# Three attention stages of a fused decoder: VectorE adds bias and ramp of the first one's operands, keys of the second are projected a stage early, and the first operands of the third come in another order

## The chip, the cores and the metric
One Trainium2 chip, all 8 of its cores. Each core runs the same program on one sequence of 512 tokens of 128 features, with no exchange between cores. The metric is the device time in microseconds of the slowest core. The kernel before took 513.68 us (median of three runs, 512.0 to 514.08).

## The reference
Four layers, each an attention and a feed-forward part, each followed by x = layernorm(x + part(x)). The three attentions with a softmax are what the change touches (16 heads of 8 features):

```python
# first (A0): causal, with a decay over the distance
Q, K, V = split_heads(x @ Wq.T + bq), split_heads(x @ Wk.T + bk), split_heads(x @ Wv.T + bv)
scores = einsum('bhid,bhjd->bhij', Q, K) / sqrt(hd) - (t_i - t_j)      # -inf where j > i
out = softmax(scores) @ V; out = out @ Wo.T + bo
# third layer (A2): keys and values come from two inputs of their own, not from x
q, k, v = relu(x @ Wq.T + bq), relu(keys @ Wk.T + bk), relu(values @ Wv.T + bv)
# fourth layer (A3): low-rank corrections on q and v, folded into the weights beforehand
q = q + ((q @ a_q) @ b_q) * 2;  v = v + ((v @ a_v) @ b_v) * 2
```

The other parts are a gated mixture of 12 experts (M0), a linear attention (L1) with its GELU block (F1), a block with ternary weights (T1), a mixture of 8 experts (M2) and a spectral product (F3).

## The kernel before
The program is a row of stages, A0, M0, L1, F1, T1, A2, M2, A3, F3. Each stage is a block in which the five engines run instruction lists written out by hand and wait on semaphores; a new block begins when all engines have ended the last one. Between two stages stands a "seam" (class Seam): VectorE takes the statistics of the layernorm, GpSimd the root, TensorE turns the normed tiles, ScalarE takes the first half of the turned activations (in the old block) and VectorE the second (in the new one).

attention_stage (from L551) serves A0, A2 and A3. Queries and keys of four heads form a group g (NG = 4 groups). An operand tile has 128 rows, 32 for each head, in which a number is held in three parts (high, low, and again), one row for the running maximum and, in A0, two rows for the decay. So each operand is made in steps: project(n) multiplies by the weights into a PSUM bank (L838); in A0 a second product of two rows adds the decay's ramp in the same bank (L844); ScalarE rounds the result with its bias into `high` (take_high, L684); lower(n) subtracts the rounded part on TensorE for the low rows (L855); ScalarE writes bank plus bias as the operand (take_operand, L698). In A2 ScalarE takes a relu into `whole` (L672) and rounds it into `high` (L676), and VectorE (L1067, first two operands) or GpSimd (L786 and L790, the other six) puts both together. The eight operands come in the order key, query of group 0, key, query of group 1, and so on. They pass through a ring of five PSUM banks. GpSimd copies each head's 32 rows of keys into a zeroed tile Kone (L798); for group 0 of A0 and A3, ScalarE copies two heads (L695) and VectorE two (L1079).

Then, for each of 64 pieces n (a group g, a block u of 128 tokens and a head hh): rows(n) is a product of scores by rows (L891, in A0 followed by the mask, L894), VectorE takes its negated maximum over the row (maximum, L1108); turn_max(b) turns a batch of maxima (L912), VectorE adds them to the queries (take_max, L1118); columns(n) is the product of scores again, turned and with the maximum subtracted (L930, in A0 with the mask, L933); ScalarE takes exp (L734) into a tile PT; weigh(k) multiplies four heads of PT by the values (L949); copy_out, turn_out and scale_out carry a finished group away (L721, L962, L1124 and L1128). A batch of maxima is 16 pieces in A0 and 8 in A2 and A3. rows(n) waits until the maximum three pieces back is taken, columns(n) for the exp three back. TensorE's list interleaves them: while operands are projected, three rows per projection in A0 and two in A2 and A3, then from columns(0) on one or two rows per columns. In A0 there are two tiles PT, and weigh(k-1) stands after the third columns product of unit k.

In T1 TensorE ends with lora.fold_weights (L513 to L517), whose results ScalarE scales (scale_mixed, L536 to L541) ahead of its half of the seam (L322). GpSimd starts A2 with its fills (L756 to L758) and a copy of the residual (L767). In A2 TensorE's seam has three filler products (L159).

## Time and profile before

| | us |
|---|---|
| median of three runs | 513.68 |
| the profiled execution's own time | 513.98 |
| its span (core 7, the slowest) | 512.4 |
| spans of the eight cores | 505.7 to 512.4 |
| TensorE busy | 467.9 (91%) |
| VectorE busy | 296.6 (58%) |
| ScalarE busy | 236.1 (46%) |
| GpSimd busy | 136.1 (27%) |

Times in the trace are microseconds from the span's start, on core 7. There A0 runs from 9.4 to about 90, A2 from about 310 to 387, A3 from about 424 to 500. A busy TensorE need not be one that works at its peak: its instructions are pipelined, and its granted clock may be the lower of two levels.

### The profile page before, as it was taken

The numbers are of one execution on the slowest core, as the hardware profiler recorded it, in microseconds if no ns is written. First come the engines' busy times: TensorE is split into PE (matmuls) and PEld (weight loads), VectorE is DVE, ScalarE is ACT, GpSimd is POOL, SyncE is SP. The second block draws the span as 40 slices with busy tenths as digits, with TensorE's granted clock in tenths as the row PEclk, the third lists the DMA queues.
The fourth block names the chain that finished last, engine by engine and source line by source line (L and its number), as shares of the span: only waits on it lengthen the run. The fifth ranks groups of instructions, "written<-read, shape, count | busy, mean of one in ns | idle before, by whom it ended". The sixth has DMA issues, their size and how long they took to land. (4 is left out here: it accounts for less than half of the span.)

```text
span 512.4 us, 9908 instructions; the slowest of 8 cores (505.7 to 512.4 us)
## 1 busy us (share of the span) xinstructions
PE 467.9 (91%) x2818; PEld 335.9 (66%) x2818; DVE 296.6 (58%) x725; ACT 236.1 (46%) x459; POOL 136.1 (27%) x156
## 2 busy tenths in 40 slices
PE   3989997999999988999998997899998998899984
PEld 1456654788888865999986873555536974555542
DVE  3366641474544474777625674988814454988715
ACT  1545555232232326556451355567672426566750
POOL 7162000364428213000002135887001005300002
PEclk9989999899999997999998878989998999999997
DMA  4400000332334202000001904100000000000000
GB/s 112 119 2 3 1 0 3 89 105 86 93 111 126 69 1 62 2 1 2 1 1 23 158 13 125 43 1 1 2 1 0 2 2 0 3 1 1 1 2 20
DMA packets 21993, 17.78 MB, mean 35 GB/s; under 512 B 5523, under 2 KB 18340, under 8 KB 21942
## 3 DMA queue, kind: packets, MB, share of 16 engines
q1 hardware_dynamic: 21078, 16.36, 12.6%
q10 hardware_dynamic: 864, 0.79, 0.6%
q8 instruction: 26, 0.43, 0.3%
q14 instruction: 25, 0.20, 0.1%
HBM read 16.88 MB, written 0.26 MB: 33 GB/s over the span
## 5 line engine op out<-in xcount | busy, mean ns | idle before, releaser
L1108 DVE TENSOR_REDUCE A_negmax<-A_psR 128x1 fp32r<-128x512 f32 (+3 forms) x192 | 110.2, 617 | 26.5 <-PE A_psR L894 17.6
L734 ACT ACTIVATE A_PT<-A_psC 128x512 f32<-128x512 f32 (+3 forms) x177 | 88.6, 548 | 54.0 <-PE A_psC L930 30.9
L269 POOL TENSOR_TENSOR g_rstd<-g_spread,g_minus_half 128x2 f32<-128x2 f32 (+1 forms) x18 | 13.3, 739 | 286.8 <-DVE g_spread L221 268.6
L891 PE MATMUL A_psR<-g_Kone,A_Qop 128*128 128x512 f32 (+3 forms) x192 | 79.1, 430 | 3.8 <-DVE A_negmax L1108 1.4
L891 PEld LDWEIGHTS A_psR<-g_Kone,A_Qop 128*128 128x128 f32 x192 | 37.3, 196 | 39.4 <-issue 37.1
L1393 ACT ACTIVATE M_gate<-M_psg,gated_weights_M_b 128x512 f32<-128x512 f32 x36 | 24.8, 689 | 57.6 <-PE M_psg L166 57.5
L930 PE MATMUL A_psC<-A_Qmax,g_Kone 128*128 128x512 f32 x120 | 48.7, 418 | 1.7 <-ACT A_whole L672 1.5
L1638 DVE SCALAR_TENSOR_TENSOR M_act<-M_psa,gated_weights_M_b,M_gate 128x512 f32<-128x512 f32 x36 | 27.0, 750 | 39.9 <-PE M_psY L1462 35.8
L949 PE MATMUL g_psX<-A_PT,A_VA 128*32 128x512 f32 (+3 forms) x384 | 46.0, 551 | 3.0 <-ACT A_PT L734 2.7
L1462 PEld LDWEIGHTS M_psY<-gated_weights_M_W,M_act 128*128 128x128 f32 x264 | 34.5, 191 | 2.9
L1462 PE MATMUL M_psY<-gated_weights_M_W,M_act 128*128 128x128 f32 x264 | 34.7, 274 | 0.0
L798 POOL CAST g_Kone<-A_Kop 32x512 fp32r<-32x512 f32 x40 | 24.8, 620 | 27.2 <-ACT A_Kop L698 20.1
L930 PEld LDWEIGHTS A_psC<-A_Qmax,g_Kone 128*128 128x128 f32 x120 | 22.7, 193 | 12.4 <-issue 9.9
L1602 DVE SCALAR_TENSOR_TENSOR g_X<-M_psY,M_w,g_X 128x128 f32<-128x128 f32 x76 | 21.4, 343 | 10.1 <-PE M_psY L1462 9.6
L930 PE MATMUL A_psC<-A_Qop,g_Kone 128*128 128x512 f32 (+3 forms) x57 | 22.5, 408 | 0.0
L1245 POOL TENSOR_TENSOR gated_weights_M_W_low<-gated_weights_M_raw,gated_weights_M_W_high 128x768 fp32r<-128x768 f32 x12 | 22.0, 1836 | 1.7 <-POOL gated_weights_M_W_high L1242 0.2
L1990 DVE SCALAR_TENSOR_TENSOR L_Q<-L_ex,L_re 64x512 f32<-64x512 f32 x16 | 11.0, 686 | 14.1 <-ACT L_re L1918 13.8
L1242 POOL CAST gated_weights_M_W_high<-gated_weights_M_raw 128x768 fp32r<-128x768 f32 x12 | 9.9, 825 | 33.2 <-DMA gated_weights_M_raw<-L_ffn_We 33.2
L949 PEld LDWEIGHTS g_psX<-A_PT,A_VA 128*32 128x32 f32 x384 | 7.8, 107 | 16.5 <-issue 15.7
L159 PE MATMUL g_psX<-g_masks,g_identb 128*128 128x256 bf16 x102 | 17.1, 293 | 0.7 <-POOL g_rstd L269 0.3
L1844 PE MATMUL L_psN<-L_VA,L_AT 128*128 128x65 f32 x128 | 17.1, 266 | 0.6 <-ACT L_S L1937 0.6
L164 PE MATMUL M_psa<-g_xT_low,gated_weights_M_W_high 128*128 128x512 f32 x36 | 17.3, 480 | 0.0
(432 smaller groups left out, 990.6 us busy)
## 6 DMA issues: line engine op xcount, KB each, us to landing
gated_weights_M_raw<-L_ffn_We SPq DMA_DIRECT2D x12, 384.0 KB, 3.8
gated_weights_M_W<-L_ffn_We SPq DMA_DIRECT2D x12, 192.0 KB, 4.3
A_raw_weights<-L_ffn_w SPq DMA_DIRECT2D x2, 512.0 KB, 6.9
experts_weights_M_W<-L_ffn_w SPq DMA_DIRECT2D x8, 128.0 KB, 4.9
M_raw_weights<-L_attn_Wq SPq DMA_DIRECT2D x1, 512.0 KB, 6.3
M_raw_weights<-L_attn_Wk SPq DMA_DIRECT2D x1, 512.0 KB, 7.0
M_raw_weights<-L_attn_Wv SPq DMA_DIRECT2D x1, 512.0 KB, 4.0
eed_forward_weights_L_Wo<-L_attn_Wo SPq DMA_DIRECT2D x1, 512.0 KB, 4.8
```

Of the source, the lines that this page charges most:

```text
L164: pe.matmul(out, left[0], right[1], start=start, stop=False, skip_group_check=True)
L734: act.activation(PT[k % PTS][:, hh, 0:N], column_bank(n)[:, 0:N], ACT.Exp).then_inc(exped, 1)
L798: pool.tensor_copy(Kone[g][block(hh), hh, :], Kop[g][block(hh), :]).then_inc(keys_by_pool, 1)
L891: mm = pe.matmul(out[:, 0:N], Qop[g][:, tokens(u)], Kone[g][:, hh, 0:N], start=True, stop=not causal, skip_group_check=True)
L930: mm = pe.matmul(out[:, 0:N], Kone[g][:, hh, tokens(u)], queries(n)[:, lo:T], start=True, stop=not causal, skip_group_check=True)
L949: mm = pe.matmul(psO[block(hh), lo:T], VA[:, u, GH * g + hh, :], PT[k % PTS][:, hh, 0:T - lo], start=(u == 0), stop=(u == NT - 1), tile_po ...
L1108: dve.tensor_reduce(negmax[b % 2][:, u, BLOCK * hh:BLOCK * hh + 1], psR[n % BANKS][:, 0:N], AX.X, ALU.max, negate=True).then_inc(maxed, 1)
L1245: pool.tensor_tensor(low, raw, high.bitcast(F32), ALU.subtract).then_inc(self.cut_low, 1)
L1393: act.activation(gate[n % 2][:], psg[n % 2][:], ACT.Gelu, bias=bias)\
L1462: mm = pe.matmul(out_of(x, t), act_[n % RING][:, t * P:(t + 1) * P], weights.second(x)[:, c, :], start=(c == 0 and t == 0), stop=(c == C_ ...
L1602: return dve.scalar_tensor_tensor(out=acc[:, t, :], in0=out_of(x, t), scalar=w[:, t, e:e + 1], in1=acc[:, t, :], op0=ALU.mult, op1=ALU.add)
L1638: dve.scalar_tensor_tensor(out=act_[n % RING][:], in0=psa[n % 2][:], scalar=bias, in1=gate[n % 2][:], op0=ALU.add, op1=ALU.mult)\
```

## The change
In A0, TensorE adds the ramp only for the first operand (key, group 0). For the others the two ramps (key's and query's) are produced once, in two PSUM banks, and ScalarE copies them into two SBUF tiles ahead of its first take_high. VectorE then makes operands 1 to 7 itself: add_ramp(n) adds the bank, the bias and the ramp tile in one scalar_tensor_tensor. add_ramp(1) stands ahead of take_values, add_ramp(2) to (7) ahead of the maxima 0, 3, 6, 9, 12 and 15. ScalarE's take_operand(1) to (7) go. A third tile PT is added; weigh(k-2) stands after the first columns product of unit k, so that two weighs follow the last columns; copy_out, turn_out and scale_out move two pieces later.

For A2 the keys of groups 0 and 1 are projected at the end of T1 (project_keys), ScalarE takes them there (take_keys) and GpSimd splits them as its first work in A2. A2's ring has six tiles instead of eight, of which VectorE makes the queries of groups 0 and 1. Three rows per projection instead of two; turn_max(0) right after rows(10); the values' product after columns(1). Only the first of the folds for A3 stays in T1; the rest (fold_rest) is done in A2 between rows(10) and rows(11), and ScalarE scales it there at the start (scale_queries) and after the operands (scale_rest). The three filler products go. GpSimd's copy of the residual comes last.

In A3 ScalarE copies three heads' keys of group 0 and VectorE one, and VectorE instead of ScalarE makes the query of group 0; rows(0) and rows(1) stand ahead of lower(2) and wait only for the first head's key, that query and, as before in order, TensorE's own list.

```diff
@@ AttentionWeights
+    def project_keys(self, pe, ps):
+        pe.wait_ge(self.loaded, self.all_loaded)
+        for g in range(self.AHEAD):
+            pe.matmul(ps[g][:], self.Wk[:, g, :], self.kT[:], start=True, stop=True).then_inc(self.keys_projected, 1)
+    def take_keys(self, act, ps):
+        act.wait_ge(self.made, 3)
+        for g in range(self.AHEAD):
+            act.wait_ge(self.keys_projected, g + 1)
+            act.activation(self.key_whole[g][:], ps[g][:], ACT.Relu, bias=self.kbias[:, g:g + 1])\
+               .then_inc(self.keys_whole, 1)
+            act.wait_ge(self.keys_whole, g + 1)
+            act.activation(self.key_high[g][:], self.key_whole[g][:], ACT.Copy).then_inc(self.keys_high, 1)
...
@@ attention_stage
-        PTS = 4 if halved else 2
+        PTS = 4 if halved else 3
...
-        tiles = [(g, s) for g in range(NG) for s in range(2)]
+        tiles = [(g, s) for g in range(NG) for s in range(2) if s or not crossed or g >= wts.AHEAD]
...
+                if causal:
+                    for i in range(2):
+                        act.wait_ge(ramps_made, i + 1)
+                        act.activation(ramps[i][:], psR[i][:], ACT.Copy).then_inc(ramps_kept, 1)
...
-                    if n:
+                    if wts.mixed and n == 2:
+                        act.wait_ge(keys_by_vector, 2)
+                    elif n and not (causal and n > 1):
                         take_operand(n - 1)
...
-                    if causal:
-                        if n == 0:
-                            pe.wait_ge(G.ramps_in, 32)
+                    if causal and n == 0:
+                        pe.wait_ge(G.ramps_in, 32)
                         mm = pe.matmul(bank(n)[:], G.ramp_rows[:, side, :], G.ramp[:, side, :], start=False, stop=True,
                                        skip_group_check=True)
+                        for i in range(2):
+                            pe.matmul(psR[i][:], G.ramp_rows[:, i, :], G.ramp[:, i, :], start=True, stop=True)\
+                              .then_inc(ramps_made, 1)
...
+                    if wts.mixed and n == 3:
+                        rows(0)
+                        rows(1)
+                        done = 2
...
-                        for _ in range(min(3 if causal else 2, (FIRST if halved else NT * GH) - done)):
+                        for _ in range(min(2 if wts.mixed else 3, (FIRST if halved else NT * GH) - done)):
                             rows(done)
+                            if crossed and done == BATCH + 2:
+                                turn_max(0)
+                                pe.wait_ge(whole_ready, 3)
+                                lora.fold_rest(pe, FOLD)
                             done += 1
...
+                    if crossed and n == 1:
+                        values()
...
-                    if not halved and hh == 2 and n > GH:
-                        weigh(g * NT + u - 1)
+                    if not halved and hh == 0 and g * NT + u > 1:
+                        weigh(g * NT + u - 2)
...
+                def add_ramp(n):
+                    g, s = tiles[n]
+                    _, bias, ops, side = sides[s]
+                    dve.wait_ge(lowered, n + 1)
+                    dve.wait_ge(ramps_kept, 2)
+                    dve.wait_ge(op_ready, n)
+                    dve.scalar_tensor_tensor(out=ops[g][:], in0=bank(n)[:], scalar=bias[:, g:g + 1], in1=ramps[side][:],
+                                             op0=ALU.add, op1=ALU.add).then_inc(op_ready, 1)
...
+                    if causal and n % 3 == 0 and n // 3 + 2 < NB:
+                        add_ramp(n // 3 + 2)
```

## Rows read from the trace of the kernel before

**Rows 1.** The page's first line and its part 1, busy us of each engine.
```profile
span 512.4 us, 9908 instructions; the slowest of 8 cores (505.7 to 512.4 us)
...
PE 467.9 (91%) x2818; PEld 335.9 (66%) x2818; DVE 296.6 (58%) x725; ACT 236.1 (46%) x459; POOL 136.1 (27%) x156
```
**Rows 2.** Windows: stretch, length, busy us by engine (instructions), granted clock, DMA.
```profile
20.40:33.30 12.90, 12.02 (x54) 5.93 (x53) 6.88 (x17) 7.02 (x11) 6.52 (x11) 1.00 0.00 1
...
36.00:37.00 1.00, 1.00 (x6) 0.60 (x5) 0.43 (x2) 0.60 (x1) 1.00 (x2) 0.50 0.00 0
...
350.00:360.00 10.00, 10.00 (x60) 5.60 (x58) 8.46 (x15) 6.30 (x12) 5.76 (x3) 1.00 0.00 1
```
**Rows 3.** Timeline, head of A0: start, duration, engine, line, form, idle before and releaser.
```profile
11.42 0.60 PE L844 MATMUL A_psC<-g_ramp,g_ramp_rows 2*128 2x512 bf16 x1
...
12.12 0.69 ACT L684 ACTIVATE A_high<-A_psC,arly_weights_decay_kbias 128x512 fp32r<-128x512 f32 x1 [6.93 <-PE A_psC L844]
...
14.49 0.80 PE L855 MATMUL A_psC<-A_high,g_low_rows 128*128 128x512 f32 x1
...
20.74 0.22 PE L891 MATMUL A_psR<-g_Kone,A_Qop 128*128 128x128 f32 x1
...
22.25 0.39 PE L844 MATMUL g_psX<-g_ramp,g_ramp_rows 2*128 2x512 bf16 x1
...
22.57 0.50 PE L855 MATMUL g_psX<-A_high,g_low_rows 128*128 128x512 f32 x1
...
33.29 0.63 PE L912 MATMUL g_psX<-g_ident_r,A_negmax 128*128 128x128 f32 x4
```
**Rows 4.** Groups by line: xcount, busy us, mean ns of one, idle before.
```profile
L1638 DVE SCALAR_TENSOR_TENSOR M_act<-M_psa,gated_weights_M_b,M_gate 128x512 f32<-128x512 f32 x36 | 27.0, 750 | 39.9 <-PE M_psY L1462 35.8
...
L798 POOL CAST g_Kone<-A_Kop 32x512 fp32r<-32x512 f32 x40 | 24.8, 620 | 27.2 <-ACT A_Kop L698 20.1
...
L786 POOL TENSOR_SCALAR A_high<-A_high,e_weights_cross_low_mask 128x512 f32<-128x512 f32 x6 | 9.4, 1562 | 1.5 <-POOL g_Kone L798 1.2 <-POOL A_Qop L790 0.3
...
L721 ACT ACTIVATE A_Osb<-g_psX 128x512 f32<-128x512 f32 x9 | 5.4, 597 | 2.2 <-PE g_psX L949 2.2
```
**Rows 5.** Timeline, tail of A0.
```profile
78.38 1.07 PE L949 MATMUL g_psX<-A_PT,A_VA 128*32 128x512 f32 x8 [0.69 <-ACT A_PT L734]
...
84.29 0.43 PE L949 MATMUL g_psX<-A_PT,A_VA 128*32 128x128 f32 x8 [0.52 <-ACT A_PT L734]
```
**Rows 6.** Timeline, end of T1 and start of A2.
```profile
306.12 1.02 PE L513 MATMUL fold<-late_weights_lora_mix_q,late_weights_lora_wqT 128*128 128x512 f32 x2
...
309.61 0.64 ACT L322 ACTIVATE g_xT_whole<-g_psX 128x256 f32<-128x256 f32 x1
...
310.52 0.99 POOL L756 MEMSET A_negmax<- 128x512 f32 x2 [1.21 <-POOLq L2242]
```
**Rows 7.** Timeline, head of A2.
```profile
312.11 2.05 PE L838 MATMUL A_psC<-middle_weights_cross_kT,middle_weights_cross_Wk 128*128 128x512 f32 x2 [0.64 <-DVE g_xT_whole L338]
...
318.20 0.94 PE L891 MATMUL A_psR<-g_Kone,A_Qop 128*128 128x512 f32 x2 [0.79 <-DVE A_Qop L1067]
...
326.41 0.40 PE L930 MATMUL A_psC<-A_Qmax,g_Kone 128*128 128x512 f32 x1
...
330.47 0.47 PE L930 MATMUL A_psC<-A_Qmax,g_Kone 128*128 128x512 f32 x1 [1.50 <-ACT A_whole L672]
330.60 0.68 DVE L1108 TENSOR_REDUCE A_negmax<-A_psR 128x1 fp32r<-128x512 f32 x1
...
337.85 1.06 PE L949 MATMUL g_psX<-A_PT,A_VA 128*32 128x512 f32 x8
```
**Rows 8.** Timeline, head of A3.
```profile
431.08 0.71 PE L891 MATMUL A_psR<-g_Kone,A_Qop 128*128 128x512 f32 x2 [0.22 <-ACT A_Qop L698]
...
444.04 1.87 DVE L1108 TENSOR_REDUCE A_negmax<-A_psR 128x1 fp32r<-128x512 f32 x3
...
450.29 1.07 PE L949 MATMUL g_psX<-A_PT,A_VA 128*32 128x512 f32 x8
```

More of the change, by code:

```diff
@@ L584, in attention_stage @@
         rden = m.sb("rden", [P, NT, GH, 1])
-        psR, psC = ([m.ps(f"ps{n}{i}", [P, T]) for i in range(BANKS)] for n in "RC")
+        if causal:
+            ramps = [m.sb(f"ramp{i}", [P, T]) for i in range(2)]
+            ramps_made, ramps_kept = m.sem("ramps_made"), m.sem("ramps_kept")
+        psR = [m.ps(f"psR{i}", [P, T]) for i in range(BANKS - len(psF))] + list(psF)
+        psC = [m.ps(f"psC{i}", [P, T]) for i in range(BANKS)]
         psT, psO = G.psX
@@ L709, in _ @@
                             take_whole(n)
+                        else:
+                            lora.scale_rest(act, FOLD)
                         continue
@@ L725, in _ @@
                     k = g * NT + u
-                    if g and n % (NT * GH) == (6 if halved else GH):
+                    if g and n % (NT * GH) == 6:
                         copy_out(g - 1)
@@ L766, in _, with fill_maxima, fill_values @@
-                if crossed:
-                    pool.tensor_tensor(x, xs[:], xs[:], ALU.add).then_inc(x_kept, 1)
-                else:
+                def fill_maxima():
+                    for tile in negmax:
+                        last = pool.memset(tile[:].bitcast(F32), 0.0)
+                    if crossed:
+                        last.then_inc(filled, 1)
+                def fill_values():
+                    pool.memset(VA[:, :, :, HD:HD + 1], 1.0)
+                    pool.memset(VA[:, :, :, HD + 1:BLOCK], 0.0).then_inc(filled, 1)
@@ new lines, in make_operand, with copy_keys @@
+                def make_operand(n):
+                    g, s = tiles[n]
+                    pool.wait_ge(high_ready, n + 1)
+                    pool.wait_ge(op_ready, n)
+                    split(n + wts.AHEAD - 2, high[n % TAKEN][:], whole[n % TAKEN][:], sides[s][2][g][:], sides[s][3], op_ready)
+                def copy_keys(g):
+                    for hh in range(GH):
+                        pool.tensor_copy(Kone[g][block(hh), hh, :], Kop[g][block(hh), :]).then_inc(keys_by_pool, 1)
+                        pool.wait_ge(keys_by_pool, GH * (g - (not crossed)) + hh + 1)
@@ new lines, in _ @@
+                if crossed:
+                    fill_maxima()
+                    early_operand(0)
+                    copy_keys(0)
+                    early_operand(1)
+                    copy_keys(1)
+                    fill_values()
+                    for n in range(2, NB):
+                        make_operand(n)
+                        g, s = tiles[n]
+                        if s == 0:
+                            pool.wait_ge(op_ready, n + 1)
+                            copy_keys(g)
+                    pool.tensor_tensor(G.X[:], xs[:], xs[:], ALU.add).then_inc(x_kept, 1)
+                else:
+                    fill_maxima()
+                    fill_values()
+                    if opening:
+                        for tile in Kone[1:]:
+                            pool.memset(tile[:].bitcast(F32), 0.0).then_inc(filled, 1)
+                        pool.wait_ge(filled, NG)
@@ L889, in rows @@
                         pe.wait_ge(maxed, n - BANKS + 1)
+                    elif causal:
+                        pe.wait_ge(ramps_kept, 2)
+                    elif lora and n == 1:
+                        pe.wait_ge(lora.made, 5)
                     out = psR[n % BANKS]
@@ L1077, in _ @@
                     dve.wait_ge(lowered, 1)
-                    for hh in range(GH // 2, GH):
+                    for hh in (1,) if wts.mixed else range(GH // 2, GH):
                         last = dve.tensor_scalar(Kone[0][block(hh), hh, :], psC[0][block(hh), :],
@@ L1129, in scale_out @@
                        .then_inc(out_scaled, 1)
-                if not halved:
+                if causal:
+                    add_ramp(1)
                     take_values()
@@ L1146, in _ @@
                         take_max(g - 1)
-                    if i == (6 if halved else 12) and g >= 2:
+                    if i == (6 if halved else 14) and g >= 2:
                         scale_out(g - 2)
@@ L2322, in _ @@
                 output_of(3)
+                geluted.wait(pe)
+                cross.project_keys(pe, psH)
                 lora.fold_weights(pe, psF)
```

123 lines of the change are left out of this document (69 added, 54 removed).

## The prediction, made before the changed kernel was run

> **What bounds the kernel now.** I began with the page: TensorE is busy 91% of the span, VectorE 58% [rows 1]. That share mixes stages, so next came the windows. In the middle of an attention stage TensorE is busy all of ten microseconds while VectorE is busy 8.5 [rows 2]: TensorE sets the pace there, and VectorE has little room. Nothing in the change takes work out of that middle. The change touches heads and tails of stages, so I read the timeline there for what each instruction waited for. In the head of A0 (20.4 to 33.3) TensorE is busy 12.0 of 12.9 us, VectorE 6.9 and ScalarE 7.0 [rows 2]: TensorE is the bound, and it is here that ramps are added. At A0's end it waits twice for an exp, 0.69 and 0.52 us [rows 5]. In A2 one wait stands out, 1.50 us for ScalarE's `whole` at 330.47 [rows 7]: the list has ScalarE take tile 7 only when a `whole` buffer is free, and the one it needs waits for GpSimd, which works through 1.56 us masks and four copies of 0.62 us per key tile [rows 4]. In A3's head rows(0) waits for ScalarE's query operand [rows 8].
>
> **A0, head.** Removed from TensorE: seven ramp products. At the slower early pace one takes 0.60 us, later 0.39, and the instruction behind it starts 0.32 us after it [rows 3]. Added: two ramp products in the slow early part, and two ScalarE copies of 0.60 us [rows 4] ahead of the first take_high. The first take_high began at 12.12, right behind the ramp's end [rows 3]. Now two more ramps (0.43 us apart, the slow pace of 512 columns, half of the 0.85 between the passes of a projection) and two copies stand before it: it begins near 13.75 and ends near 14.45. lower(0) stood at 14.49 behind the second projection [rows 3], so this costs nothing; that projection, which starts two ramps later but has no ramp of its own behind it, is the cover. If it were gone the price would be 1.6 us. After that two ramps at about 0.5 and one at 0.32 are missing, less what TensorE gave for the added ones: rows(0) moves from 20.74 [rows 3] to about 20.0, a gain of 0.75. rows(0) also needs add_ramp(1) and then the values from VectorE; both are ready near 19.9, so this gain is not larger.
>
> From there TensorE saves 0.32 us [rows 3] in each of five turns, 1.6 us: by its own list turn_max(0), at 33.29 before [rows 3], could come at 33.29 - 0.75 - 1.6 = 30.9. But VectorE has to have taken sixteen maxima first. It was busy 6.88 us in the stretch [rows 2] and gets six additions of a bank, a bias and a tile. Their price isn't in this stage; the nearest row is the same operation on the same shape, 0.75 us [rows 4], 4.5 us in all. 6.88 + 4.5 = 11.4 us from 19.65 is 31.05 if it never idles. It will: each turn hands on from lower(n) to add_ramp, maxima and back to rows(n), which waits for the maximum three pieces back. A quarter microsecond lost in each of four or five turns gives 32.2. I take that: turn_max(0) **1.1 us earlier**, bounds 2.3 (TensorE's list) and a loss of 2.2 (nothing of the 4.5 us hidden, against the 2.3). ScalarE's seven evictions of 0.69 go at no gain; it has idle time. The first Kone copies of GpSimd start with operand 2 as before.
>
> **A0, weighs.** With a third PT and weigh(k-2) after the first columns product, the exps a weigh needs are older by two pieces: the wait of 0.69 goes. At the end weigh(14) now stands behind the last columns product, while ScalarE makes the last exps, and covers the 0.52 us wait; about 0.1 of it may remain. I count **1.1 us**; bounds 0 and 1.3. The other order of copy_out, turn_out and scale_out moves two pieces with it, at nothing.
>
> **T1 and A2.** In T1 TensorE gets two key projections (1.7 us by the 1.02 that two passes take with their drain [rows 6], of which 0.86 is the pitch) and loses the smaller folds (1.4 us); it had half a microsecond in hand before the seam's turn. ScalarE's four take_keys cost 2.6 us by ScalarE's evictions of 0.69 [rows 3] and 0.60 [rows 4] against five scalings before. They end just before 310.0; the seam's activation stood at 309.61 [rows 6], and the block's end waits for it: 0.4 us later. A2's projections start at about 312.5 instead of 312.11 [rows 7]. As before four of them stand ahead of rows(0), about 5.1 us, two in the slow pace (2.05 for two passes [rows 7]): rows(0) at 317.65 instead of 318.20 [rows 7], the half microsecond being the wait for VectorE's query operand that is gone, as the query is now the first tile. GpSimd has to have the first key by then. It starts at 310.5 with 0.99 of fills [rows 6], the mask is 1.56 and its sum I bound by the same, then 0.62 for a copy [rows 4]: about 315.7, two microseconds in hand. VectorE then takes nine maxima at full pace (three rows per projection, not two), turn_max(0) comes a microsecond earlier, fold_rest (1.4 us) stands behind it but the values' product no longer does: columns(0) at 325.6, before 326.41 [rows 7]. From there VectorE sets the pace: maximum(14) started at 330.60 in A2 and at 444.04 in A3, and the first weigh came 7.25 and 6.25 us later [rows 7, 8]. A3 has neither the ScalarE wait nor the half pace after it, and the new A2, whose six tiles need no late buffer, should look like it: maximum(14) near 329.4, after a short wait for the values' product, and the first weigh near 336.1 instead of 337.85. A gain of **1.7 us** with the 0.4 already in it; bounds 0.4 (only the earlier columns(0), half of it) and 3.
>
> **A3.** VectorE makes the first query while ScalarE copies three keys: rows(0) can go at 430.05 instead of 431.08 [rows 8]. But lower(2) then waits for ScalarE, which has a third copy ahead of take_high(2), until 431.0. Each further turn is full of TensorE's work, so what stays is **0.3 us**; bounds 0 and 1.0.
>
> **Sum.** 1.1 + 1.1 + 1.7 + 0.3 = 4.2 us. The profiled execution took 513.98, 1.6 more than its span of 512.4; 513.98 - 4.2 = 509.8, and as this execution lies 0.3 above the median of the runs, 509.5 for the median. M0 and M2, which follow, shift with the stage ahead.
>
> **Rivals.** (a) TensorE's clock. After the stall at the end of A0's head the granted clock was 0.50 of full, the lower of its two levels (1.2 and 2.4 GHz), at 36 to 37 [rows 2], where TensorE is the bound; it was low for 3.4 us, which cost about 1.7. The change makes TensorE wait more often in that head, from 28 on, and takes the fillers from A2's seam. If the lower level lasts 6 us longer in A0 (+3.0, against 1.1 and 1.1) and all four projections in A2 run at the slow pace (+1.7 instead of -0.5, so 1.7 + 0.4 - 1.2 = +0.9, the late stall being gone), the sum is 3.0 - 2.2 + 0.9 - 0.3 = +1.4: 515.1. It decides where VectorE has less than about 1 us of idle time in A0's head.
> The Trainium skill says, in "TensorE: Matmul & The Clock Gate", Part 1, that the default state of the array is throttled and that activity releases it, which speaks against removing TensorE work and fillers while other engines are waited for. The trace agrees that a stall came before the 0.50 [rows 2].
> (b) The opposite: the shorter head escapes that low stretch and TensorE's list decides: A0 gives 2.3 + 1.7 + 1.1 = 5.1, A2 2.0, A3 0.3: 506.3. (c) The edits do what they say, but the wins fall where something else is late: A0's head is bound by VectorE to about zero gain and A2's first weigh gains only 0.4, so that 1.1 + 0.4 = 1.5 stays: 512.2. The slowest core may also be one on which the clock takes away what the others gain.
>
> **How the numbers follow.** Forecast 0.43 (508 to 511.1), (a) 0.12, (b) 0.18, (c) 0.27. The range runs from 506.0 to 514.2: it leaves out the worse part of (a), and a little of (b). About 0.5% (2.6 us) is what a measurement can tell from no change: faster by over that, below 511.1, is the forecast, (b) and a small part of (c), 0.66. Within it: most of (c) and of (a), 0.28. Slower: (a) with A0's additions unhidden, 0.06.
>
> **What would show it.** In the new profile: ramp products (L844 before) three instead of eight; VectorE's additions near 0.75 us; turn_max(0) of A0 about 32.2 where the first projection is at 9.44; no wait of TensorE for an exp near the end of A0 but one below 0.2; no wait for `whole` in A2, the first weigh 23.6 us after the first projection instead of 25.7; A3's first rows one microsecond, its columns(0) only 0.3 us earlier. The prediction is wrong if the additions cost well over 0.75 us, if the granted clock in A0 after the head is lower for longer than before, or if a new wait on GpSimd's keys appears in A2.

## The result, and the profile after

The changed kernel took **511.07 us** (median; 510.24 to 511.2 in six of eight executions) beside 513.75 for the kernel before in the same series: ratio 0.9951, 95% interval 0.9935 to 0.9968, so 2.5 us or 0.5% faster. The forecast was 509.5 with a range of 506.0 to 514.2. In some executions of any of these kernels the cores of one die, sometimes of both, run a part of the program at a lower clock; ratios leave these out (two of eight for the changed kernel, but five of eight for `x12_fill_seams` below, whose median is therefore above that of before while its ratio is below, and whose trace is of such an execution, with cores 0 to 3 slowed).

The page of the changed kernel, first line and part 1, profiled execution 511.15 us [rows 1]:
```profile
span 509.6 us, 9918 instructions; the slowest of 8 cores (500.5 to 509.6 us)
...
PE 463.9 (91%) x2810; PEld 333.1 (65%) x2810; DVE 300.7 (59%) x732; ACT 233.5 (46%) x454; POOL 136.4 (27%) x156
```
TensorE is busy 4.0 us less (the two traces are of different cores) and its share is still 91%. The page says no more than that. What tells more is to read the same marks on all 8 cores, because the slowest core need not be the same one. I take four starts from the timeline of each core: the first projection of an attention stage, its turn_max(0), its columns(0), and the first product of the residual at its end. In A0 (us, core 0 to 7):

| | turn_max(0) after the first projection, mean | rows(0) to turn_max(0) | columns(0) to the residual, core 0 to 7 |
|---|---|---|---|
| before | 23.60 | 12.55 on every core | 47.78, 47.77, 49.35, 47.75, 47.78, 47.78, 50.48, 49.34 |
| after | 21.71 | 11.79 | 49.67, 49.23, 49.35, 49.82, 49.29, 50.12, 49.22, 50.01 |

So the head's first half is 1.9 us shorter, **and the stretch behind it, in which the change takes nothing away but two waits, is longer on every core**: 1.1 us in the mean, 1.9 where it had been 47.78. Between turn_max(0) and columns(0) another 0.3 us is lost (2.04 us in the mean before, 2.35 after).

The whole of A0 (from seam to seam) went from 84.30 to 83.31 us in the mean of the cores, A2 from 80.02 to 79.14, T1 from 15.18 to 15.45, an A3 at full clock from 79.19 to 78.95. A0 would have gained less but for its end: from the residual's first product to the next seam's first turn it takes 8.57 us in the mean before and 7.92 after. Part of that is a wait of VectorE between two of its own instructions, for the scaling of the last output, which is gone; core 7 before, then core 5 after:
```profile
87.56 0.23 DVE L1157 TENSOR_TENSOR A_O<-A_psR,A_rden 128x64 f32<-128x64 f32 x1 [0.46 <-DVE A_rden L1153]
```
```profile
86.05 0.23 DVE L1292 TENSOR_TENSOR A_O<-A_psR,A_rden 128x64 f32<-128x64 f32 x1
```
It goes with the ramps (8.01 us with the ramps alone); why was not tested.

Windows of A0 in the changed kernel, slowest core (stretch, length, busy us by engine, granted clock, DMA) [rows 2]:
```profile
20.40:32.00 11.60, 9.54 (x48) 5.74 (x46) 10.38 (x24) 2.76 (x4) 7.96 (x15) 1.00 0.01 2
32.00:38.60 6.60, 6.32 (x26) 4.15 (x25) 3.17 (x9) 2.39 (x4) 6.16 (x6) 0.50 0.00 1
```
TensorE, busy 12.02 of 12.90 us in the head before, is busy 9.54 of 11.60 now, and VectorE 10.38: the bound of the head has changed engines. Behind this head come 6.6 us at a granted clock of 0.50, the lower of the two levels (1.2 of 2.4 GHz); before, the slowest core had 3.4. TensorE waited in the head before as well, but less; its two waits on core 7, in the head and just behind it:
```profile
32.81 0.30 PE L891 MATMUL A_psR<-g_Kone,A_Qop 128*128 128x128 f32 x1 [0.77 <-POOL g_Kone L798]
...
35.06 0.36 PE L891 MATMUL A_psR<-g_Kone,A_Qop 128*128 128x256 f32 x1 [0.58 <-DVE A_negmax L1108]
```
Between rows(0) and columns(0) that makes 1.5 us of waiting on every core before, and 2.1 to 2.6 us in the changed kernel.

Timeline of the same core, TensorE in A0's head and then VectorE [rows 3]:
```profile
8.76 2.05 PE L926 MATMUL A_psC<-g_xT_whole,early_weights_decay_Wk 128*128 128x512 f32 x2 [1.00 <-DVE g_xT_whole L338]
10.74 0.60 PE L931 MATMUL A_psC<-g_ramp,g_ramp_rows 2*128 2x512 bf16 x1
11.14 1.06 PE L934 MATMUL A_psR<-g_ramp,g_ramp_rows 2*128 2x512 bf16 x2
...
28.78 0.47 PE L994 MATMUL A_psR<-g_Kone,A_Qop 128*128 128x512 f32 x1 [0.43 <-DVE A_negmax L1240]
...
30.95 0.30 PE L994 MATMUL A_psR<-g_Kone,A_Qop 128*128 128x128 f32 x1 [1.63 <-DVE A_Qop L1212]
...
31.23 0.63 PE L1015 MATMUL g_psX<-g_ident_r,A_negmax 128*128 128x128 f32 x4
```
```profile
27.30 0.74 DVE L1212 SCALAR_TENSOR_TENSOR A_Kop<-A_psC,arly_weights_decay_kbias,A_ramp 128x512 fp32r<-128x512 f32 x1
27.95 1.88 DVE L1240 TENSOR_REDUCE A_negmax<-A_psR 128x1 fp32r<-128x512 f32 x3
29.75 0.74 DVE L1212 SCALAR_TENSOR_TENSOR A_Qop<-A_psC,arly_weights_decay_qbias,A_ramp 128x512 fp32r<-128x512 f32 x1
30.41 0.68 DVE L1240 TENSOR_REDUCE A_negmax<-A_psR 128x1 fp32r<-128x512 f32 x1
```
Three ramp products are left and an addition takes 0.74 us, as priced from [rows 4]. The row to look at is 30.95: TensorE waits 1.63 us ahead of rows(16) for the eighth operand, which VectorE makes at 29.75 behind three maxima and ends at 30.5. From 27.30 on VectorE has no gap.

A0's tail in the changed kernel [rows 5]:
```profile
78.69 1.06 PE L1055 MATMUL g_psX<-A_PT,A_VA 128*32 128x512 f32 x8 [0.53 <-ACT A_Osb L782]
```
Both waits for an exp are gone and one of 0.53 us for ScalarE's copy_out has come.

A2, TensorE's timeline, then two windows [rows 7]:
```profile
309.91 3.75 PE L926 MATMUL A_psC<-g_xT_whole,middle_weights_cross_Wq 128*128 128x512 f32 x4 [0.97 <-DVE g_xT_whole L338]
313.46 1.91 PE L926 MATMUL A_psC<-middle_weights_cross_kT,middle_weights_cross_Wk 128*128 128x512 f32 x2
...
322.02 0.56 PE L1015 MATMUL g_psX<-g_ident_r,A_negmax 128*128 128x128 f32 x4
...
324.04 0.39 PE L1036 MATMUL A_psC<-A_Qmax,g_Kone 128*128 128x512 f32 x1
...
329.22 0.47 PE L994 MATMUL A_psR<-g_Kone,A_Qop 128*128 128x512 f32 x1 [1.02 <-DVE A_negmax L1240]
...
334.65 1.07 PE L1055 MATMUL g_psX<-A_PT,A_VA 128*32 128x512 f32 x8
```
```profile
310.00:312.00 2.00, 2.00 (x3) 0.97 (x4) 0.00 (x0) 0.00 (x0) 1.85 (x2) 0.50 0.07 8
312.00:314.00 2.00, 2.00 (x3) 0.76 (x3) 0.43 (x1) 1.56 (x3) 1.60 (x4) 0.50 0.36 89
314.00:316.00 2.00, 2.00 (x5) 0.76 (x3) 1.04 (x2) 1.61 (x3) 1.62 (x3) 0.69 1.08 378
```
The wait for `whole` is gone. The first weigh comes 24.74 us after the first projection here (25.74 before). Not all of that wait was won: the row of 329.22 shows 1.02 us for VectorE's maximum, which the kernel before doesn't have there. And three projections, six passes, take 5.3 us at half the clock, where before only the first two passes were slow (2.05 us [rows 7]), and turn_max(0) comes 12.1 us after the first projection against 12.4.

### The profile page after: what moved, and what is told of

The parts are those of the page before. It is cut to its first block and busy times, and to the rows that moved or that the text cites. A ratio compares the mean times of both kernels' runs of the same rounds, so it can differ in the third digit from the quotient of the medians.

```text
span 509.6 us, 9918 instructions; the slowest of 8 cores (500.5 to 509.6 us)
## 1 busy us (share of the span) xinstructions
PE 463.9 (91%) x2810; PEld 333.1 (65%) x2810; DVE 300.7 (59%) x732; ACT 233.5 (46%) x454; POOL 136.4 (27%) x156
## 5 line engine op out<-in xcount | busy, mean ns | idle before, releaser
L1240 DVE TENSOR_REDUCE A_negmax<-A_psR 128x1 fp32r<-128x512 f32 (+3 forms) x150 | 84.5, 599 | 20.1 <-PE A_psR L997 13.9
L994 PE MATMUL A_psR<-g_Kone,A_Qop 128*128 128x512 f32 (+3 forms) x150 | 61.9, 428 | 5.3 <-DVE A_negmax L1240 3.1
L994 PEld LDWEIGHTS A_psR<-g_Kone,A_Qop 128*128 128x128 f32 x150 | 29.5, 198 | 34.0 <-issue 32.7
L1036 PE MATMUL A_psC<-A_Qmax,g_Kone 128*128 128x512 f32 x120 | 47.6, 409 | 0.0
L1597 PEld LDWEIGHTS M_psY<-gated_weights_M_W,M_act 128*128 128x128 f32 x264 | 34.5, 191 | 2.9
L1240 DVE TENSOR_REDUCE A_negmax<-fold 128x1 fp32r<-128x512 f32 x42 | 27.2, 682 | 1.2 <-PE fold L994 1.1
L278 PE MATMUL g_psX<-g_ident,g_xs 128*128 128x128 f32 x32 | 8.3, 312 | 11.9 <-DVE g_xs L250 4.5
L994 PE MATMUL fold<-g_Kone,A_Qop 128*128 128x512 f32 x42 | 18.0, 433 | 0.6 <-DVE A_negmax L1240 0.2
```

The lines of the kernel that those rows point to most:

```text
L994: mm = pe.matmul(out[:, 0:N], Qop[g][:, tokens(u)], Kone[g][:, hh, 0:N], start=True, stop=not causal, skip_group_check=True)
L1036: mm = pe.matmul(out[:, 0:N], Kone[g][:, hh, tokens(u)], queries(n)[:, lo:T], start=True, stop=not causal, skip_group_check=True)
L1240: dve.tensor_reduce(negmax[b % 2][:, u, BLOCK * hh:BLOCK * hh + 1], psR[n % BANKS][:, 0:N], AX.X, ALU.max, negate=True).then_inc(maxed, 1)
L1597: mm = pe.matmul(out_of(x, t), act_[n % RING][:, t * P:(t + 1) * P], weights.second(x)[:, c, :], start=(c == 0 and t == 0), stop=(c == C_ ...
```

## The experiments

My theory behind the result (**G**): the head's gain is real, but TensorE idles more in it, the granted clock falls behind it on every core and takes the gain back. The rivals: VectorE ate the gain already in the head; the new order of weigh does it; the seam of A2 is another matter. All ratios are to the kernel before. "A0", "A2" and so on with a time mean the stage from seam to seam, in the mean of the 8 cores of the one profiled execution.

**Undo the ramps** (all else as changed).
```diff
-                if causal and n == 0:
+                if causal:
...
-                    if causal and n % 3 == 0 and n // 3 + 2 < NB:
-                        add_ramp(n // 3 + 2)
```


> The changed kernel with one part undone: A0's operands come again from TensorE's ramp products, one for each of the eight, and ScalarE and VectorE take them as before; weigh, the order of the seam and A3 stay changed. Theory G (what the head gains, the clock takes back): in the changed kernel all 8 cores run about the first 40 us after columns(0) of A0 from a granted clock of 0.50, where only cores 2, 6 and 7 did before. With the products back, rows(0) to turn_max(0) grows from 11.78 to 12.56 us on each core, columns(0) to the last product from about 49.5 back to about 48 us on most cores, and A0 as a whole differs from the changed kernel's 83.3 us by less than 0.6; the total stays within 0.8 us of the changed kernel. Rival H (the head's gain is real and stays): A0 grows by all of the head's 1.4 us or more, and the total with it.


511.67 us, ratio 0.9953 (0.9930 to 0.9976): no difference from the changed kernel in the total. rows(0) to turn_max(0) 12.56 on every core. columns(0) to the residual: 47.66 on three cores, 49.25 on five. A0 is 84.76 in the mean, 1.45 more than the changed kernel, which G had put below 0.6. So G holds for the three cores; on the other five the clock fell as well, and there the head's gain is lost with nothing back. In the stage means rival H was nearer. 0.5 us of the 1.45 lie behind the residual, where the ramps' return brings VectorE's wait back. The total doesn't show A0's loss: the slowest of 8 cores is drawn from a scatter of several us, and the two intervals leave room for 1.5 us. (The low stretch itself lasts 6.6 us in the windows above, not the 40 us that the expectation speaks of.)

**The ramps alone** (on the kernel before).
```diff
+                if causal:
+                    add_ramp(1)
+                    take_values()
...
+                    if causal and n % 3 == 0 and n // 3 + 2 < NB:
+                        add_ramp(n // 3 + 2)
```


> The kernel before with A0's ramp part alone: ScalarE keeps two ramp tiles, VectorE adds bias and ramp for operands 1 to 7. Nothing of weigh, seam or A3. Theory G: turn_max(0) comes 1.4 us earlier after the first projection, and columns(0) to the last product takes 49.3 us or more on all cores instead of 47.78 on five of them, so that A0's mean changes by less than 0.5 us and the total by less than 0.7 of the 513.7 us. Rival H: A0 is 1.4 us shorter on all cores and the total is 512.3. Rival W (the low clock comes from the changed weigh order, not from the head): 47.8 us stay on most cores, and the total is 512.3 as well.


511.74 us, ratio 0.9980 (0.9958 to 1.0002). turn_max(0) 21.84 us after the first projection (1.8 earlier), columns(0) to the residual 49.28 to 49.91 on **all 8** cores, A0 83.88 in the mean, 0.4 below before. As G has it; H and W fall, since weigh is untouched here and the low clock is there. The marks say so; the total, foreseen within 1.4 us of each other by all three, could not.

**Weigh undone.** The edit touches A0 only, as A2 and A3 take the other branch; the expectation of up to 1.0 us in A2 overlooked that.
```diff
-        PTS = 4 if halved else 3
+        PTS = 4 if halved else 2
...
-                    if not halved and hh == 0 and g * NT + u > 1:
-                        weigh(g * NT + u - 2)
+                    if not halved and hh == 2 and n > GH:
+                        weigh(g * NT + u - 1)
```


> The changed kernel with weigh as before in A0 and A2: two tiles of exponentials instead of three, weigh one unit behind instead of two, copy_out, turn_out and the scaling at their earlier places. Theory G: the wait of 0.69 us for the exponentials and the one of 0.52 at the end are back in A0 and the 0.53 us wait of weigh(12) for copy_out(2) goes, so A0 grows by 0.5 to 1.0 us and A2 by 0 to 1.0; the low clock after A0's head stays on all cores; total 511.8 to 512.8. Rival W (the new weigh order itself lowers the clock): columns(0) to the last product comes back to 47.8 us on most cores of A0, and the total is 510.5 or below.


510.08 us, ratio 0.9929 (0.9911 to 0.9947), if anything faster than the changed kernel; the intervals overlap. columns(0) to the residual 49.34 to 50.14 on all cores, mean 49.73 against 49.59. So weigh's order doesn't lower the clock, though the total came out where W had put it. A0 is 0.8 us longer, as the expectation had it, but 0.4 of that lies ahead of rows(0), which weigh can't reach, and 0.2 between turn_max(0) and columns(0); only 0.14 lie behind columns(0), and 0.09 behind the residual. That disputes the prediction's second term, so it was priced again without the clock, below.

**Fill the head.** If idling is the cause, products that nobody reads must bring the clock back.
```diff
+                    occupy(pe, G, psO[:, 0:2 * P], 10)
                     pe.wait_ge(op_ready, NB)
                     for n in range(done, LEAD):
+                        if n == LEAD - 1:
+                            occupy(pe, G, psO[:, 0:2 * P], 4)
                         rows(n)
```


> The changed kernel with products whose result nobody reads: ten of 128x256 into the idle bank psO just before TensorE waits for operand 7 (ahead of rows(16)), and four more ahead of the last rows that lead. They are to fill the 1.63 us wait for add_ramp(7) and what idles behind it. Theory G: the granted clock after columns(0) stays at 1.0 on most cores, columns(0) to the last product falls from about 49.5 to about 47.9 us, columns(0) is at most 0.5 us later, and A0 is 1.0 to 1.8 us shorter: total 509.3 to 510.2. Rival N (the clock falls whatever fills the head's last 5 us, since it hangs on what came earlier): no change of the tail, total 511 or 0.5 above for what the products cost themselves.


**508.06 us, ratio 0.9898 (0.9882 to 0.9915)**: 0.9947 of the changed kernel (interval about 0.992 to 0.997), 2.7 us. columns(0) to the residual is 47.61 to 47.65 on all 8 cores; turn_max(0) stands at 21.75 as before the filling, so the fourteen products cost nothing. The windows of core 4, same stretches as above:
```profile
20.40:32.00 11.60, 10.46 (x60) 6.55 (x60) 10.30 (x23) 2.75 (x4) 8.22 (x15) 1.00 0.02 4
32.00:38.60 6.60, 6.39 (x47) 4.39 (x48) 5.29 (x13) 4.23 (x8) 6.17 (x6) 1.00 0.00 1
```
TensorE is busy 10.46 instead of 9.54 us in the head, and the 6.6 us behind it run at 1.00, with 47 products in them instead of 26. A0 falls to 81.06, by 2.25, more than the 1.0 to 1.8 expected. That is G shown, and N is out.

**Fill the head, weigh undone.** The two edits above together.


> The kernel with filled head (products that nobody reads in A0's head, granted clock 1.0 after it on all cores) and weigh as before the change, which prices weigh's new order without the clock's noise. My prediction had 1.1 us for it in A0. Theory P (the prediction's): columns(0) to the last product takes 48.6 to 48.8 us instead of the filled kernel's 47.62 on every core, total 509.1. Theory Q (the waits of 0.69 and 0.52 us that go come back as the 0.53 us for copy_out(2) and as waits in the rows; before clean cores had 47.78): 47.6 to 47.9 us, total within 0.5 of 508.06.


47.74 to 47.78 us against 47.61 to 47.65: weigh's new order is worth **0.14 us** there and 0.09 behind the residual (7.66 to 7.57 until the next seam), not 1.1. 509.02 us, ratio 0.9921 (0.9893 to 0.9949): above the 508.06 by more than Theory Q allowed, with intervals that overlap. The rows show where it went. Every wait of TensorE of 0.25 us or more between columns(0) and the residual, core 4; first with weigh as before, then as changed:
```profile
68.86 0.63 PE L1015 MATMUL g_psX<-g_ident_r,A_negmax 128*128 128x128 f32 x4 [0.43 <-DVE A_negmax L1244]
74.24 1.06 PE L1055 MATMUL g_psX<-A_PT,A_VA 128*32 128x512 f32 x8 [0.69 <-ACT A_PT L795]
80.15 0.42 PE L1055 MATMUL g_psX<-A_PT,A_VA 128*32 128x128 f32 x8 [0.52 <-ACT A_PT L795]
```
```profile
44.73 0.47 PE L1036 MATMUL A_psC<-A_Qop,g_Kone 128*128 128x512 f32 x1 [0.25 <-ACT A_PT L795]
58.02 0.47 PE L1036 MATMUL A_psC<-A_Qop,g_Kone 128*128 128x512 f32 x1 [0.25 <-ACT A_PT L795]
70.99 0.47 PE L1036 MATMUL A_psC<-A_Qop,g_Kone 128*128 128x512 f32 x1 [0.68 <-DVE A_Qop L1253]
75.79 1.06 PE L1055 MATMUL g_psX<-A_PT,A_VA 128*32 128x512 f32 x8 [0.52 <-ACT A_Osb L782]
```
1.64 us of waits before, 1.70 after. A weigh that doesn't wait lets TensorE run ahead to the next thing that ScalarE or VectorE hasn't finished: a bank of columns that the exps still hold, take_max of the last group, for which VectorE is as late as it was for turn_max, the copy of the last output.

**Fill the head of the kernel before.** The same fourteen products.


> The kernel before with the same fourteen products that nobody reads in A0's head (ten ahead of the wait for the eighth operand, four ahead of the last rows that lead). It tells what the change is worth once the clock is left out. Theory G: columns(0) to the last product is 47.78 us on all 8 cores instead of five, A0 is 0.5 to 1.0 us shorter than 84.3, total 512.6 to 513.2; against the changed kernel with filled head (508.06) the change is then worth 4.4 to 5.0 us. Rival: the ten products lie on the path here, since TensorE didn't wait ahead of rows(16) as long as it does in the changed kernel: turn_max(0) is up to 1.5 us later and the total is 513.5 or more.


512.92 us, ratio 0.9985 (0.9967 to 1.0003), 47.75 to 47.77 us on all 8 cores: the clock is whole here as well, and gives too little to be told from nothing, since only three of 8 cores had lost it. A0 is 0.2 us shorter, not the 0.5 to 1.0 expected: what the clock gives (0.7 us behind columns(0)) is taken in this execution by a rows(0) that comes 0.6 us later. The products aren't on the path: rows(0) to turn_max(0) is 12.56. With both kernels filled the change is worth 0.9898 / 0.9985 = 0.9913 (0.989 to 0.994 when the two intervals are combined), that is **4.5 us** (3.2 to 5.7). Without the filling it is worth 2.5 (1.6 to 3.3); the table below parts the two better.

**Late ramps.** Is the 1.63 us VectorE's list?
```diff
-                    pe.wait_ge(op_ready, NB)
+                    pe.wait_ge(op_ready, len(RING))
...
-                    if causal and n % 3 == 0 and n // 3 + 2 < NB:
-                        add_ramp(n // 3 + 2)
+                    if causal and (n in (0, 3, 6, 9) or n in (18, 19)):
+                        add_ramp(n // 3 + 2 if n < 10 else n - 12)
```


> The changed kernel with VectorE's ramps for the last two operands of A0 later in its list: add_ramp(6) and add_ramp(7) behind the maxima 18 and 19 instead of 12 and 15. TensorE waits for five operands ahead of rows(16), and for the others ahead of columns 0, 1 and 2. Theory H (the 1.63 us for which TensorE waits ahead of rows(16) is the length of VectorE's list ahead of maximum(15)): that wait falls to 0.5 us or less, columns(0) comes 0.5 to 1.0 us earlier after turn_max(0) or is held by operand 5's own wait. Theory G: what idles less in the head keeps the clock up on some cores, so A0 is 0.5 to 2.2 us shorter than the changed kernel's 83.3. If the low clock stays on all cores, A0 is 0 to 0.8 us shorter and the total 510.3 to 511.


509.66 us, ratio 0.9931 (0.9906 to 0.9956). rows(0) to turn_max(0) falls to 10.59 us on every core, 1.2 less, so it was the list. Where the clock is whole, 0.5 of it comes back behind columns(0) (48.1 us against the 47.6 of the filled head). Four cores keep the clock (48.11 to 48.14 us), three lose it (50.33 to 50.44), one in part (49.08). The same idle times stand on both kinds. Timeline of core 5, which lost it, and its window behind them; then that window on core 0, which didn't:
```profile
28.23 0.63 PE L1015 MATMUL g_psX<-g_ident_r,A_negmax 128*128 128x128 f32 x4 [0.83 <-DVE A_negmax L1240]
...
30.00 0.55 PE L994 MATMUL A_psR<-g_Kone,A_Qop 128*128 128x256 f32 x1 [0.59 <-DVE A_negmax L1240]
```
```profile
30.00:32.00 2.00, 2.00 (x7) 1.33 (x7) 1.99 (x6) 0.55 (x1) 1.21 (x2) 0.50 0.00 0
```
```profile
30.00:32.00 2.00, 1.58 (x8) 0.98 (x8) 2.00 (x6) 0.60 (x1) 0.89 (x2) 1.00 0.00 0
```
The waits there are 0.82 and 0.59 us on core 0. In all TensorE waits 1.5 us between rows(0) and columns(0), as in the kernel before, and as there the fall differs from core to core, where it had been on all 8.

**Fill A2's seam.**
```diff
-                entry.take_tensor(pe, None if opening or lora else psR[2][:, 0:2 * P])
+                entry.take_tensor(pe, None if opening else psR[0][:, 0:2 * P])
```


> The changed kernel with the three products that nobody reads back in A2's seam (ahead of its first projection), which the change had taken out there. In the changed kernel A2's first six product passes take 5.3 us from a granted clock of 0.50, in the kernel before some 3.2. Theory S (without them the clock stays low about 2 us longer into A2, which is where the missing microsecond of turn_max(0) is): the clock is back at 1.0 some 1 to 2 us earlier after the first projection, and A2 is 0.5 to 1.0 us shorter than 79.1, total 510.2 to 510.7. Rival F (fold_rest, 1.3 us between turn_max(0) and columns(0), and the order itself set the head): A2 changes by less than 0.3 us, total within 0.4 of 511.07. Rival L: the three products lie on the path and cost 0.3 to 0.6 us: A2 or T1 longer by that.


510.92 us, ratio 0.9951 (0.9932 to 0.9971). TensorE, core 7:
```profile
310.25 2.94 PE L926 MATMUL A_psC<-g_xT_whole,middle_weights_cross_Wq 128*128 128x512 f32 x4 [0.33 <-DVE g_xT_whole L338]
...
321.30 0.56 PE L1015 MATMUL g_psX<-g_ident_r,A_negmax 128*128 128x128 f32 x4
```
The four passes take 2.94 instead of 3.75 us and turn_max(0) comes 11.05 us after the first projection (11.05 to 11.11 on six cores) instead of 12.1: the missing microsecond, as S has it. On cores 0, 2 and 7 the first weigh then comes 23.7 us after the first projection, a microsecond earlier too. On cores 3, 4 and 6 it comes 24.7 to 24.8: there the wait for VectorE's maximum is 1.4 us instead of 1.0, and the clock falls behind it. Cores 3 and 0, the wait and a window behind it:
```profile
327.21 0.47 PE L994 MATMUL A_psR<-g_Kone,A_Qop 128*128 128x512 f32 x1 [1.43 <-DVE A_negmax L1240]
329.00:331.00 2.00, 2.00 (x6) 1.61 (x5) 1.84 (x4) 1.49 (x3) 1.85 (x2) 0.50 0.00 0
```
```profile
326.39 0.47 PE L994 MATMUL A_psR<-g_Kone,A_Qop 128*128 128x512 f32 x1 [1.02 <-DVE A_negmax L1240]
329.00:331.00 2.00, 2.00 (x8) 1.08 (x7) 2.00 (x5) 1.61 (x4) 1.85 (x2) 1.00 0.00 0
```
A2 falls from 79.14 to 78.42 in the mean, on three cores to 77.8. But the total stays: on those three M2 takes 34.5 to 34.6 us instead of 33.3, on two others 34.3.

**Combinations.** Head and seam filled; late ramps with a filled head (seven products ahead of turn_max(0), five ahead of the last rows); all three; and these with fuller seams everywhere (seven products instead of two and three instead of one in the normalisation, class Seam).


> Filled head of A0 (ten and four products that nobody reads) and the three such products back in A2's seam: the two edits together. Alone they gave 508.06 us and, against the changed kernel's 511.07, 510.92. If their gains add: A0 81.0 us and A2 78.4 us in the stage means, total 507.4 to 508.0. Where A2 came out at 77.8 us on four cores, the stage behind it took 34.5 us instead of 33.3; if that goes with a shorter A2, the total stays at 508.0 to 508.4.


509.63 us, ratio 0.9931 (0.9907 to 0.9955). A2 is 78.26 in the mean, yet the ratio is above that of the filled head alone (the intervals touch): worse than expected.


> Late ramps and filled head together: add_ramp(6) and (7) behind the maxima 18 and 19, seven products that nobody reads ahead of turn_max(0) and five ahead of the last rows that lead. Late ramps alone brought rows(0) to turn_max(0) down to 10.59 us, but three of 8 cores ran 50.4 us behind columns(0) at a granted clock that fell to 0.50, the clean ones 48.13. Expected: 10.6 to 10.8 us and 48.1 us on all 8 cores, A0 80.6 us, total 507.0 to 507.8, the fastest of these. If the low clock stays on some cores the total is 508.5 to 509.5.


**507.86 us, ratio 0.9864 (0.9835 to 0.9892)**. 10.60 us to turn_max(0), 48.11 to 48.14 behind columns(0) on all 8 cores, A0 80.58. As expected by the marks, and the fastest that I would keep: 1.4% below before, 0.9% (0.5 to 1.2) below the changed kernel.


> Late ramps, filled head and the three products in A2's seam together. If all add: 0.3 to 0.6 us below the version without the seam's products, 506.6 to 507.4; if A2's gain is taken back behind it, the same as that version.


509.23 us, ratio 0.9903 (0.9879 to 0.9927), no better. Windows at M2's entry, first core 0, whose A2 took 78.8 us and whose M2 took 33.2, then core 2 with 77.8 and 34.5:
```profile
378.43:380.43 2.00, 0.82 (x4) 0.42 (x5) 1.33 (x5) 0.38 (x1) 0.88 (x3) 1.00 0.00 0
380.43:382.43 2.00, 1.70 (x12) 1.22 (x13) 0.77 (x2) 0.38 (x1) 0.51 (x1) 1.00 0.00 0
382.43:384.43 2.00, 2.00 (x21) 2.00 (x20) 0.00 (x0) 1.09 (x2) 0.00 (x0) 1.00 0.00 0
```
```profile
378.43:380.43 2.00, 0.82 (x5) 0.43 (x5) 1.33 (x5) 0.38 (x1) 0.89 (x3) 1.00 0.00 0
380.43:382.43 2.00, 1.70 (x10) 1.23 (x11) 0.77 (x2) 0.38 (x1) 0.51 (x1) 0.69 0.00 0
382.43:384.43 2.00, 2.00 (x11) 2.00 (x11) 0.00 (x0) 0.26 (x1) 0.00 (x0) 0.50 0.00 0
```
The same idling in the seam, and the clock falls on one core and not on the other. A short A2 goes with it often, but neither always nor only then: with head and seam filled, two of the five cores with an A2 of 77.7 to 77.9 us kept 33.3 us in M2, and in the kernel before four cores with A2 at 79.8 to 81.0 took 34.3 to 34.8.


> The version with late ramps, filled head and filled seam of A2, and in the normalisation that opens every stage some more products that nobody reads: seven instead of two where TensorE waits 0.82 us, three instead of one where it waits 0.47. In that version six of 8 cores took 34.5 to 34.7 us for M2 and ran at 0.50 from its entry, two took 33.2 at 1.00 behind the same idle times. If the fall there hangs on how TensorE idles in the seam, all cores take about 33.2 us for M2 while A2 stays at 77.8 on most, and the stages F1, T1 and F3, which scatter by 1 to 2.5 us between cores, come out at their low ends: total 506 to 507.5. If the low clock only moves to another place, or the added products lie on the path (0.1 to 0.3 us in each of nine seams), the total is 508 to 511.


Ratio 0.9825 (0.9784 to 0.9867), the median 517.29 (for both see the note on the result). M2 takes 33.41 to 33.46 us on all 8 cores and F3 7.10 or 7.11 on seven of them, as expected if the fall there hangs on how TensorE idles in the seam. That isn't shown by it: A2 on cores 4 to 7 is 78.8, not 77.8, and the changed kernel itself has 33.2 to 33.3 in M2 on all 8 cores without the added products. As the ratio rests on three executions of eight, I wouldn't keep this version.

The time of the slowest core hides much of this. The spans of all 8 cores are on record for each execution; their mean, over the executions that the ratios use, with its standard error:

| | mean span of the 8 cores, us |
|---|---|
| before (each series beside the versions) | 508.5 to 508.6 (0.15 to 0.26) |
| changed | 506.35 (0.15) |
| ramps undone | 507.4 (0.3) |
| ramps alone | 507.8 (0.15) |
| weigh undone | 506.8 (0.3) |
| head filled | 504.3 (0.1) |
| head filled, weigh undone | 504.8 (0.2) |
| before, head filled | 508.5 (0.2) |
| late ramps | 504.6 (0.3) |
| A2's seam filled | 506.6 (0.2) |
| head and A2's seam filled | 504.5 (0.2) |
| late ramps, head filled | 503.5 (0.15) |
| late ramps, head and A2's seam filled | 504.2 (0.3) |
| the same, all seams fuller (three executions) | 500.8 (0.2) |

By it the change is worth 2.2 us as it stands and 4.2 with both heads filled, while the filling alone is worth 2.0 in the changed kernel and nothing that can be told in the one before; undoing the ramps does cost 1.0 us; filling A2's seam gives nothing; and the fuller seams give 3.4 us, more than the filling of the head; where, wasn't looked into.

## Why the prediction was right or wrong

The time lay in the range and the sign was right. The sum was 4.2 us; 2.5 came by the ratio and 4.5 with both heads filled. That nearness is luck: it hides two terms that were off in opposite directions, a gain behind A0's residual that the sum didn't have, and a rival that I had at 0.12. The median also lies only 0.03 us inside the 511.1 at which I had ended the forecast.

- **A0's head, 1.1 us (bounds 2.3 and -2.2): mis-sized, low.** turn_max(0) comes 1.9 us earlier after the first projection in the mean, 1.4 on the core that is profiled (22.47 against 23.85). The prices held: 0.74 to 0.75 us per addition, three ramps left. rows(0) comes 1.1 us earlier in the mean, not 0.75, but it scatters between the cores (9.1 to 12.9 us after the first projection before, 9.1 to 10.7 after), and the 0.35 lies within that. From rows(0) to turn_max(0) 0.76 is gained of TensorE's 1.6; VectorE holds the rest, as the step said, and moving two additions gives 1.2 of it, 0.5 of which is paid back behind columns(0).
- **What that head does to the clock** was rival (a), "if the lower level lasts 6 us longer", and it half came. The fall stood on three of 8 cores before and on all 8 after; in place of 3.0 us it cost 1.9 in the mean of the cores that had been clean (2.3 at most) and 1.1 in the mean of all. With the 0.3 us ahead of columns(0), filling the head gives A0 2.25 us back. The point from which it was to decide, VectorE with under about 1 us idle in the head, was not quite reached: it is busy 10.38 of 11.60 us, so 1.2 idle. My mistake was this point and the chance, not the mechanism: [rows 2] already showed a core with 0.50 behind this very stall, and the step lengthened TensorE's waits by design. "The prediction is wrong if ... the granted clock in A0 after the head is lower for longer than before" was met.
- **A0's weighs, 1.1 us (bounds 0 and 1.3): the step that failed.** Both waits went, as forecast; the time didn't. It gave 0.23 us by the filled pair, because the waits moved to columns(), take_max's operand and copy_out ("at nothing" for the moved copies was wrong too: the 0.53 us wait is copy_out's).
- **T1 and A2, 1.7 us (bounds 0.4 and 3): 0.6 in the stage means** (A2 0.88, T1 -0.27), inside the bounds. The wait of 1.50 us for `whole` went, but one of 1.02 us for VectorE's maximum stands in its place: first weigh 1.0 us earlier after the first projection, where the step had 2.1 (23.6 us). With the fillers back it is 23.7 on the three cores that kept the clock, and A2 77.8, so the step's order was right and the clock at A2's entry took half of it. "turn_max(0) comes a microsecond earlier" failed: 0.34 in the mean. The step had two projections at the slow pace; there are three on this core, since the three fillers are gone, and with fillers the microsecond appears (11.05 us). T1's 0.4 was 0.27, and 0.09 by its shortest cores. GpSimd's key was in time.
- **A3, 0.3 us: right**, 0.25 by the clean stages. columns(0) comes 14.98 us after the first projection and 15.18 before, rows(0) 0.9 earlier.
- **A0's end, at nothing in the sum:** 0.65 us gained behind the residual in the mean, 0.09 of it weigh's.
- **Rival (c)**, a head bound by VectorE to no gain, is out. **Rival (b)**, a head that escapes the low clock, didn't happen by itself; the filled versions are what it would look like, and they reach 507.9 to 508.1, not 506.3: of its terms the weighs' 1.1 was 0.23 and A2's 2.0 was 0.9.

The Trainium skill's rule that I had weighed ("TensorE: Matmul & The Clock Gate", Part 1: throttled by default, released by activity) speaks for what was found, and here the runs agree: fourteen products whose results nobody reads took columns(0) to the residual from 49.6 to 47.6 us. I had cited it and then left it at 0.12.

Open: why VectorE's wait of 0.46 us at A0's end goes with the ramps, why the same idling keeps the clock on one core and loses it on the next, and what the shares of the seam and of the shorter A2 are in M2's fall. None of these was tried apart.

## What to carry to other kernels

When work is taken off TensorE in a place where another engine is the next bound, ask what fills the hole: here 1.9 us were won in the head and 1.9 lost behind it, on every core that had run clean, until products that nobody reads stood in the hole. Before adding up waits that an edit removes, ask which engine produced them; if it is as far behind as before, the wait moves (1.64 us became 1.70) and only a later bound counts. And measure by marks on every core: an A0 that was longer by 1.45 us couldn't be told in the slowest core's time, where the mean span of all cores shows 1.0 us and a mark 0.14.

## What the runs showed that I had not expected

- The clock's cost can be read off a mark alone: columns(0) to the residual is the same to 0.04 us on every clean core of a kernel, and 1.0 to 2.7 us longer where the clock fell.
- Filler products in A0's head pay for themselves or cost nothing: fourteen of them, from ratio 0.9951 to 0.9898; on the kernel before to 0.9985. The three in A2's seam shorten A2 by 0.7 us and the total by nothing.
- A clock won in one stage can be lost in the next: A2 1.0 us shorter and M2 1.3 us longer on the same cores, with the same idle times in between. That the one causes the other isn't shown.
